# Products of the identity on TensorE ahead of three stages of a graph and LSTM kernel

### What does this kernel compute?

```python
h = jnp.maximum(_layernorm(x, axis=-1), 0.0)
x = x + _L0_gnn_ref(h, adj, ...)   # two graph convolutions, then LSTMs over windows of 1 to 4 nodes
h = jnp.maximum(_layernorm(x, axis=-1), 0.0)
x = x + _L1_gnn_ref(h, adj, ...)

# _L0_gnn_ref
h = relu(einsum('ts,bsh->bth', adj, x @ Wg0 + bg0))
h = relu(einsum('ts,bsh->bth', adj, h @ Wg1 + bg1))
for p in range(1, 5):              # windows of p nodes; the last hidden state replaces node p - 1
    ...

# _L1_gnn_ref
agg = einsum('nm,bmd->bnd', A_hat, features)   # A_hat: (adj + identity), scaled by degrees
h = relu(_batchnorm(agg @ W1.T + b1, g1, be1)) # statistics over all 64 * 128 rows
out = _batchnorm(h @ W2.T + b2, g2, be2)       # the same
```

### Which lines change?

A function that issues n float32 products of the 128x128 identity with itself is called at four places in TensorE's program: twice around the first product (16 and 12 products), once behind the closing loop (12) and once behind the second linear layer (13). No instruction reads their results, which go to parts of PSUM banks that are not otherwise in use at that time. The first call waits until GpSimd has written the identity.

```diff
@@ -888,8 +888,16 @@
             adjT_mov = adj_sb[:, 1, :]
 
 
+            def keep_busy(bank, n):
+
+                for _ in range(n):
+                    nc.tensor.matmul(ps[:, bank, 2 * P:3 * P], ident[:], ident[:], start=True, stop=True)
+
+            pe.wait_ge(ident_ready, 2)
+            keep_busy(7, 16)
             pe.wait_ge(graph_loaded, 32)
             nc.tensor.matmul(ps[:, 7, 0:P], gcn_b_sb[:, 0, :], adjT_mov, start=True, stop=True).then_inc(row_bias_done, 1)
+            keep_busy(6, 12)
 
             def data_times(bank, data, moving, done):
 
@@ -993,6 +1001,8 @@
                     first_linear(1)
             closing_loop(last_products, aggregate, pe, 5)
 
+            keep_busy(4, 12)
+
             def second_linear(t, q):
                 at_least(pe, z_stats, t - 1)
                 for k in range(H1):
@@ -1005,6 +1015,8 @@
             with pe.Fori(1, NT // 4) as i:
                 for t in range(4):
                     second_linear(4 * i + t, t % 2)
+
+            keep_busy(7, 13)
 
             def turn_out(t, h, n):
                 pe.wait_ge(zt_ready, t + n)
```

### Where does the old version spend its time?

How to read it: one execution, slowest core, us unless ns; L and a number is a source line. 1 busy time by engine, 2 the same in 40 slices (tenths; PEclk the granted TensorE clock), 3 DMA queues, 4 the chain that set the end, 5 groups by cost and what they waited for, 6 DMA issues and landing times.

```text
span 458.4 us, 8788 instructions
## 1 busy us (share of the span) xinstructions
PE 409.1 (89%) x2317; PEld 332.6 (73%) x2317; DVE 336.8 (73%) x868; ACT 329.4 (72%) x627; POOL 244.2 (53%) x250
## 2 busy tenths in 40 slices
PE   1698999999879999999999999998599987869964
PEld 1477787887658888999999999998587753423343
DVE  4979999954267576677666676667888999856676
ACT  1359788888887776777677787776368877869544
POOL 2448666655566555565455565556878878300000
PEclk9979999999999999999999999999779999989989
DMA  8700000000000000000000000000000000000017
GB/s 272 314 1 0 1 0 0 0 0 1 1 0 0 0 2 1 0 0 1 1 1 0 0 2 1 1 2 0 1 1 1 1 1 0 0 0 1 0 49 318
DMA packets 3626, 11.20 MB, mean 24 GB/s; under 512 B 785, under 2 KB 1169, under 8 KB 3217
## 3 DMA queue, kind: packets, MB, share of 16 engines
q1 hardware_dynamic: 3600, 10.90, 6.3%
HBM read 6.71 MB, written 4.19 MB: 24 GB/s over the span
## 4 chain that ended last, share of the span: by engine, by line
PE 43%; DVE 20%; issue 18%; POOL 7%; ACT 7%; DVEq 2%; DMA 1%; POOLq 1%; SPq 0%; ACTq 0%
PE ps L903 12%; PE ps L905 12%; PE ps L904 12%; PE ps L897 4%; DVE st L619 3%; DVE gates L761 2%; POOL h_lo L413 2%; DVE c L645 2%; DVE X L825 2%; DVE st L844 2%; POOL rstd L386 2%; PE ps L1014 1%; ACT h_hi L556 1%; ACT gates L495 1%; POOL gates L445 1%
## 5 line engine op out<-in xcount | busy, mean ns | idle before, releaser
L495 ACT ACTIVATE gates<-ps,lstm_bias 128x512 f32<-128x512 f32 (+2 forms) x264 | 140.3, 567 | 39.5 <-PE ps L905 35.0
L761 DVE TENSOR_TENSOR gates<-gates 128x336 f32<-128x336 f32 (+2 forms) x72 | 51.9, 721 | 57.4 <-ACT gates L510 57.4
L903 PE MATMUL ps<-h_hi,w_hi 128*128 (+3 forms) x264 | 86.6, 328 | 3.5 <-ACT gates L495 3.4
L903 PE MATMUL ps<-rec_hi,w_hi 128*128 (+3 forms) x240 | 80.8, 337 | 4.7 <-DVE rec_lo L717 4.6
L904 PE MATMUL ps<-h_lo,w_hi 128*128 (+3 forms) x264 | 84.1, 319 | 0.0
L905 PE MATMUL ps<-h_hi,w_lo 128*128 (+3 forms) x264 | 84.0, 318 | 0.0
L905 PE MATMUL ps<-rec_hi,w_lo 128*128 (+3 forms) x240 | 79.5, 331 | 0.0
L904 PE MATMUL ps<-rec_lo,w_hi 128*128 (+3 forms) x240 | 79.2, 330 | 0.0
L438 POOL TENSOR_TENSOR rec_lo<-gates,rec_hi 128x256 f32 (+5 forms) x48 | 44.6, 929 | 39.9 <-DVE rec_hi L765 39.9
L903 PEld LDWEIGHTS ps<-h_hi,w_hi 128*128 128x128 f32 x264 | 50.6, 191 | 9.4 <-POOL h_lo L413 2.5
L903 PEld LDWEIGHTS ps<-rec_hi,w_hi 128*128 128x128 f32 x240 | 45.7, 190 | 10.2 <-issue 4.4
(11 more groups left out here) (100 smaller groups left out, 794.0 us busy)
## 6 DMA issues: line engine op xcount, KB each, us to landing
out<-X SPq DMA_DIRECT2D x6, 512.0 KB, 2.7
X<-x SPq DMA_DIRECT2D x2, 1024.0 KB, 13.8
c<-lstm_w SPq DMA_DIRECT2D x1, 1792.0 KB, 10.2
X<-x SPq DMA_DIRECT2D x3, 512.0 KB, 7.0
out<-X SPq DMA_DIRECT2D x4, 256.0 KB, 2.0
X<-x SPq DMA_DIRECT2D x2, 256.0 KB, 3.9
graph_sb<-graph SPq DMA_DIRECT2D x1, 256.0 KB, 2.9
lin_sb<-lin_w SPq DMA_DIRECT2D x2, 128.0 KB, 13.2
```

The source lines that it names most:

```text
L495: nc.scalar.activation(dst, ps[:, k_bank, 0:n], func, bias=bias).then_inc(done, 1)
L761: nc.vector.tensor_tensor(gates[:, q, O_, 0:n], gates[:, q, O_, 0:n], gates[:, q, G_, 0:n], ALU.mult).then_inc(hid_ready, 1)
L903: nc.tensor.matmul(out_at, w_hi[:, m, w], hi, start=start, stop=False)
```

### How fast was the old version?

| | before |
|---|---|
| time, median of 3 runs | 460.06 us (458.83 to 462.72) |
| the profiled execution's own time | 460.17 us |
| its span | 458.4 us |
| TensorE matmul (PE) busy | 409.1 us, 89% |
| VectorE (DVE) busy | 336.8 us, 73% |
| ScalarE (ACT) busy | 329.4 us, 72% |
| GpSimd (POOL) busy | 244.2 us, 53% |
| mean granted TensorE clock | 0.972 |

### Did it help?

New time over old: 0.9956, so close to no change.

| | before | after |
|---|---|---|
| median of 22 runs each | 459.30 us (456.93 to 463.70) | 457.81 us (456.06 to 459.88) |
| ratio, 95% interval | | 0.9956 [0.9934, 0.9977] |
| the profiled execution's own time | 460.17 us | 457.55 us |
| its span | 458.4 us | 455.7 us |
| TensorE matmul busy | 409.1 us, 89% | 416.8 us, 91% |

The account below looks back on a forecast made before the run. TensorE was read as busy 89% of the span, each site by what ends last there; 0 + 1.5 + 0.4 = 1.9 us from 460.06 gave 458.2 us, 8 times in 10 between 456.3 and 460.6 us.

Parts of the forecast that it names:

- First aggregate: Ahead of the first aggregate: products make it quick, but VectorE paces this stretch, so 0 us is saved.
- Second linear layer: Ahead of the second linear layer: products in TensorE's 3.48 us idle time hold the clock, saving 1.5 us.
- Output: Ahead of the transpositions: they start at full clock, winning about ScalarE's 0.47 us wait before the pairs of tiles: 0.4 us.
- The fillers fit into the idle times: At the two late sites: 24 passes take 3.2 us and 26 take 3.4 us, inside 3.48 and 3.47 us idle.
- The rival: Late sites: clock falls first, fillers overrun by 2.7 and 3.3 us, about 466 us; slower by over 1%: 0.03.

### Why was the prediction right?

The main cause of the measured gain: with TensorE kept busy ahead of the second linear layer, its clock no longer falls to half there (1.00 from 405 to 415 us, where means of 0.88 and 0.78 stood before), and that layer, which TensorE paces (busy 5.00 of 5 us from 410 to 415 us), is 1.50 us shorter (31.07 us against 32.57 us from the batch norm's aggregation to the last statistics). With the twelve products at that place alone the kernel took 457.90 us against 459.41 us, ratio 0.9968 [0.9942, 0.9995].

The prediction summed 0 + 1.5 + 0.4 = 1.9 us, 458.2 us; measured were 457.81 us and a ratio worth 2.0 us (the medians differ by 1.5 us). It started from 460.06 us, the median of three runs; over 22 runs the kernel before took 459.30 us, from which the same sum gives 457.4 us. So the sum is borne out by the parts below, while the last tenths of the total depend on which runs one takes. Point by point:

- *First aggregate: 0, since VectorE paces the first tiles.* Right, as far as the trace reaches. With products of the identity around the first product (the early products) the eight passes went from 2.08 to 1.16 us, but from the landing of the second tile of x to VectorE's first addition of the convolution's bias (L730) it took 15.63 us before and 15.65 us after. With the early products alone the kernel took 459.28 us, ratio 0.9992 [0.9971, 1.0014], which is no gain but does not exclude one of about 1 us. The half-rate stretch that follows, from about 23 to 30 us, stayed, as forecast: TensorE still idles over 4 us ahead of it.
- *Second linear layer: 1.5 us.* Right, and measured as 1.50 us in the whole change, 1.51 us with these products alone. The estimate came from the granted clock of the kernel before: means of 0.88 and 0.78 over two stretches of 5 us are 1.7 us of full-speed time lost, a little less on the path because TensorE waited for ScalarE during some of it (0.59 us up to 409.24 us). The Trainium skill, TensorE: Matmul & The Clock Gate, section "Terms", prices a throttled stretch in the same way, its length times the missing share of the clock; by that the estimate is the same 1.7 us, and the trace gave 1.5 us on the path.
- *Output: 0.4 us.* Right in size: 0.49 us from the last statistics to the last addition, 0.48 us with the products ahead of the transpositions alone; 0.3 to 0.4 us to the end of the span. The place was nearly right too. ScalarE's wait of 0.47 us for TensorE is gone; it stood ahead of the second pair of tiles, not of the first. The transpositions ran at full clock, but they then waited for ScalarE (about 0.7 us a tile) and VectorE, so the rest of the stage gained little. Timing alone does not resolve it: with these products alone the kernel took 459.18 us against 459.41 us, ratio 1.0002 [0.9985, 1.0020]; it rests on the traces.
- *The fillers fit into the idle times (3.2 of 3.48 us, 3.4 of 3.47 us).* Right, with more room than forecast: the first late filler ended 0.80 us and the second 0.57 us before the next product could start. The rows used for the price, eight passes in 1.06 us, hold the last pass's tail; in a long row a pass costs 2.84 / 24 = 0.118 us.
- *The rival: fillers at half rate overrun and cost 6 us.* It did not happen, as the clock was still full at both places. The overrun itself is real: with 24 and 26 products in place of 12 and 13 at the two late places and none early, at full clock, the stages' first products began 1.7 and 2.2 us late, 0.74 and 1.39 us of which were left at the stages' ends, and the kernel took 459.90 us, ratio 1.0024 [0.9998, 1.0049]. What outlasts the idle time is paid in part. Fillers at half rate were not run.

What the two profiled executions differ in beyond that, 0.84 us up to the linear layer, is not put down to the change: in this part the four experiments and the two kernels lie between 405.44 and 408.73 us, in no order that follows the early products (405.70 and 406.82 us with them; 405.44, 406.04, 406.54 and 408.73 us without). The landing of the second tile of x moves in it, too: 7.89 and 8.88 us with early products; 7.42, 7.58, 7.67 and 8.40 us without. And most of the 0.84 us lies between VectorE's first and last addition to x in the closing loop (L825), where half-rate stretches of changing length and place lie as well: 70.90 us in the kernel before, 70.15 us after, but 70.15, 70.18 and 70.24 us in the three experiments without early products. So the profiled execution before was the odd one there; why is open.

### What carries over to other kernels?

Fill an idle time of TensorE only where its clock is at half afterwards and TensorE paces the stage behind it: the same kind of products won 1.50 us ahead of a layer that it paced, 0.49 us ahead of one that ScalarE and VectorE nearly paced, and nothing that the trace shows ahead of one that VectorE paced. Size the filler from the idle time and the cost of a pass at full clock, and leave room: here twice the length at the two late places lost all that had been gained. And read a small gain from marks within the trace, on an engine whose work is the same before and after; the time of a run alone could show the 1.5 us, but not the 0.5 us.

### What did the runs show of the hardware?

The clock can fall after TensorE has resumed work, so that the stage behind an idle time pays for it: in the kernel before, TensorE idled until 407.53 us, and the granted clock fell from 1.00 to 0.50 at 408.8 us.

How long the clock stays at half behind the same idle time is not fixed. Behind 3.48 us of idle time the second linear layer took 32.57 us before, 32.56 us with the early products alone, and 33.21 us with the output's products alone, with the same instructions in that layer. In the last the clock fell at 408.9 us, 0.8 us before the layer's first product, and was back at 1.00 only at 415.7 us; before, it fell 1.3 us behind the first product and was back at 412.2 us. Against the 31.07 us with the clock held, the half-rate stretch cost 1.5 us in one execution and 2.1 us in another. The Trainium skill, TensorE: Matmul & The Clock Gate, section "What's actually happening", says that the monitor behind the clock runs freely and does not start anew with the kernel, so that the place of a change varies from run to run; these traces agree as to the place, 1.3 us behind the first product in one and 0.8 us ahead of it in the other. Why one stretch was longer is open.

The granted clock that the profile gives for the first microseconds is not to be relied on. Before, it reads 1.00 from 10.6 to 13 us, while the first aggregate took 2.08 us for eight passes; the same eight passes take 2.08 us at 23.80 us, where the clock reads 0.50, and 1.16 us in the first aggregate with the early products. The durations of the rows tell the clock there.
